# A two-layer graph network on one core: keys in three rows, picks made in PSUM, the scan one pick later

## The chip, the cores and the metric

One NeuronCore of a Trainium2 chip. The metric is the device time of one execution in microseconds (us). Lines (L758) are those of the kernel before; PE is TensorE, DVE VectorE, ACT ScalarE, POOL GpSimd, SP the engine that only issues transfers.

## The reference

```python
h = relu(layernorm(x))                                      # 3125 nodes, 48 features
x = x + (1 + eps) * h + segment_sum(relu(h[src] + edge_attr), dst)      # layer 0
h = relu(layernorm(x))
e = (h[dst] - h[src]) @ theta.T + theta_b + (h @ phi.T + phi_b)[src]
x = x + where(isneginf(m), 0, m)    with m = segment_max(e, dst)        # layer 1
```

There are 103,125 edges, sorted by dst. Both layers are the same three steps for each edge: fetch one row of a node table by src, combine, and reduce over runs of equal dst.

## The kernel before

**Tiling.** The edges lie in 128 partitions of 806 columns. A layer takes them in 26 chunks of T = 31 columns, two buffers deep (s = 0, 1). In a scan over the 31 columns of each feature the segments are reduced; `same` resets it at a new dst.

**Two ways to fetch.** Of the 31 columns POOL fetches G = 15 with one indirect transfer each (L386, L391): `idx` is copied by ACT (L451) once the chunk two before is summed, and the rows land in `gat` (layer 0) or straight in `attr` (layer 1). The other Q = 16 columns go over PE: SP spreads their keys over all partitions (`load_key`, L271), five one-hot tiles of 128 x 2048 are made of them, 0 to 2 by DVE (`onehot_of`, L735), 3 and 4 by ACT in two instructions each (`find_gap`, L477, then `close_gap`, L481), and PE multiplies them with the table (L985). A group is 4 columns, so a chunk has four groups of 5 x 8 = 40 matmuls. A group's result holds five candidate blocks for each edge side by side in PSUM, in one of two slots; `pick` (L758) takes block 0 and then copies blocks 1 to 4 over it, each under its mask (L774). Group n starts once pick n - 2 has read its slot (`psum_read`).

**Order on the engines.** No planner sets it; each queue is written out by hand.
- DVE, `chunk` (L825): one-hot tile 0 of the next chunk, pick 0, copy and scan of the previous chunk (L742, L745), pick 1, tile 1, pick 2, tile 2, the addition of the gathered part (L785, layer 0), pick 3, the addition of the picked part (L790, layer 0). The copy waits for the message of the previous chunk.
- ACT, `chunk` (L535): the gap of tile 3 of the next chunk, `unpack` of the previous chunk's scan into `rows` (L515, waits for the scan), `spread_keep` (L519, into the one scan mask in PSUM, so it cannot come before the scan that reads the old one), half a row count (layer 0, L469 and L471), close of tile 3, gap and close of tile 4; then it waits for this chunk's picks (and the gathers), copies `idx`, writes `msg` (L524) and `mine`, and counts the other half.
- PE: at group 0 of a chunk it waits, tile by tile, for that chunk's one-hot tiles (L971).
- SP: keys two chunks ahead, the store of `rows` (L309), and in layer 0 the load of `attr` two chunks ahead (L286); the last two chunks load 127 partitions at L352, since the last partition has fewer edges.

**The ends.** The last chunk is scanned in two parts of 23 and 8 columns (`CUT`, `TB`). Then row ends are fetched out of `scan_d` (25 indirect transfers, L441), what carries over partitions is added by PE with `fixsel`, and layer 0 goes on to a layernorm, two weight products and the table of layer 1, in six groups of nodes (`NODES`). `fixsel` is selected by POOL (L418), which then also sets two tiles for the weight product.

## Time and profile before

| | |
|---|---|
| median of 3 runs | 1242.59 us (1239.75 to 1246.02) |
| the profiled execution's own time | 1244.56 us |
| its span, first to last instruction | 1242.7 us |
| mean granted clock of TensorE | 0.926 |
| busy: PE, DVE, ACT, POOL | 1046.8, 864.4, 848.0, 922.9 us |
| layer 0: first PE matmul to last | 18 to 578 us |
| between the layers | 578 to 647 us |
| layer 1, then the tail | 647 to 1183 us, to 1242.7 |

The page lists the costliest groups under this heading: `line engine op out<-in xcount | busy, mean ns | idle before, releaser`. The last columns say how long the engine stood idle just before those instructions, and what ended it. Matmuls are pipelined: 283 ns is the length of one, but 160 of them run in 18.36 us. A timeline row is start, length, engine, line, operation, and in brackets the idle time before it. POOL's 0.30 "issue" ahead of each indirect transfer is idle time in which it waited for nothing that the profile shows. The span is 1.9 us shorter than the execution's own time, which is 2.0 us above the median.

### The profile page before, as it was taken

The page shows a single profiled execution, that of the slowest core. Times are in us where ns is not written, and L with a number is a line of the kernel's source. Part 1 is how long each engine was busy: PE and PEld are TensorE (multiplying, and loading weights), DVE is VectorE, ACT ScalarE, POOL GpSimd, SP SyncE. Part 2 cuts the span into 40 slices and gives each one's busy share as a digit, 9 for nine tenths or more (in the row PEclk, how much of TensorE's full clock was granted, in tenths as well). Part 3 has the DMA queues.
Part 4 walks back from the last instruction along what each step waited for, and adds up shares of the span by engine and source line. Part 5 has one row for each costly group of instructions (what it writes and reads, how often), then busy time and mean ns, then how long its engine had stood idle before and what let it go on. Part 6 is the DMA issues. An engine that isn't in the chain of part 4 may idle for free. (4 is left out here: it accounts for less than half of the span.)

```text
span 1242.7 us, 22798 instructions
## 1 busy us (share of the span) xinstructions
PE 1046.8 (84%) x8580; PEld 1022.6 (82%) x8580; DVE 864.4 (70%) x1525; ACT 848.0 (68%) x656; POOL 922.9 (74%) x860
## 2 busy tenths in 40 slices
PE   3989999999989899986469989898989999999940
PEld 3988899888988898885469889898989889989930
DVE  8778686877777686866646677676767677677642
ACT  4877778787867777774444777777777677777720
POOL 4777777777777777777547777777777777777735
PEclk9999999999999999998559999999999999999955
DMA  7234334343424343323121323232323232323212
GB/s 189 66 104 125 107 111 122 100 132 85 148 83 138 94 125 108 99 75 112 33 50 35 100 61 93 67 93 67 92 68 86 74 85 75 100 60 84 46 57 35
DMA packets 60245, 111.31 MB, mean 90 GB/s; under 512 B 29410, under 2 KB 43074, under 8 KB 60224
## 3 DMA queue, kind: packets, MB, share of 16 engines
q1 hardware_dynamic: 33664, 90.58, 20.9%
q0 software_dynamic: 26560, 20.45, 11.2%
q8 instruction: 12, 0.20, 0.1%
q14 instruction: 9, 0.07, 0.0%
HBM read 69.32 MB, written 41.65 MB: 89 GB/s over the span
## 5 line engine op out<-in xcount | busy, mean ns | idle before, releaser
L985 PE MATMUL banks<-parts,onehot 128*128 128x240 f32 x8320 | 1003.4, 283 | 105.7 <-DVE attr L774 42.7
L985 PEld LDWEIGHTS banks<-parts,onehot 128*128 128x128 f32 x8320 | 982.9, 195 | 121.5 <-DVE attr L774 47.3
L391 POOL DMA_INDIRECT gat<-table_d,idx x390 | 433.9, 1112 | 134.5 <-issue 134.5
L391 POOL DMA_INDIRECT attr<-table_d,idx x390 | 417.9, 1072 | 131.4 <-issue 117.3
L524 ACT ACTIVATE msg<-attr 128x1488 f32<-128x1488 f32 (+1 forms) x52 | 154.2, 2965 | 132.7 <-DMA attr<-table_d,idx 117.3
L477 ACT ACTIVATE gap<-keyraw,below 128x2048 f16<-128x2048 f16 x104 | 208.0, 2000 | 3.2 <-issue 0.8
L515 ACT COPY rows<-state 128x1488 f32<-128x1488 f32 (+1 forms) x52 | 152.5, 2932 | 74.8 <-DVE state L745 51.4
L735 DVE TENSOR_SCALAR onehot<-keyraw,level 128x2048 fp32r<-128x2048 f16 x156 | 201.6, 1293 | 0.2
L481 ACT ACTIVATE onehot<-gap 128x2048 fp32r<-128x2048 f16 x104 | 199.3, 1916 | 1.7
L745 DVE TENSOR_TENSOR_SCAN state<-banks,msg 128x1536 f32<-128x1536 f32 x50 | 167.8, 3356 | 1.7
L774 DVE COPY_PREDICATED picked<-mine,banks 128x192 f32<-128x192 uint8 x416 | 156.8, 377 | 14.3
L774 DVE COPY_PREDICATED attr<-mine,banks 128x192 f32<-128x192 uint8 x416 | 156.7, 377 | 14.3
L785 DVE TENSOR_TENSOR attr<-attr,gat 128x720 f32<-128x720 f32 x26 | 30.8, 1184 | 118.9 <-DMA gat<-table_d,idx 110.7
L770 DVE COPY attr<-banks 128x192 f32<-128x192 f32 x104 | 36.3, 349 | 73.0 <-PE banks L985 73.0
L441 POOL DMA_INDIRECT val<-scan_d,end_i x50 | 50.2, 1005 | 34.1 <-issue 30.6
L451 ACT COPY idx<-src_i 128x31 int32 (+1 forms) x52 | 11.2, 217 | 93.5 <-DVE attr L790 90.4
L519 ACT ACTIVATE banks<-same 128x1488 f32 (+2 forms) x52 | 73.1, 1406 | 0.1
L742 DVE COPY msg<-state 128x48 f32<-128x48 f32 x50 | 11.4, 228 | 80.6 <-ACT msg L524 79.8
L770 DVE COPY picked<-banks 128x192 f32<-128x192 f32 x104 | 36.0, 346 | 5.0 <-PE banks L985 4.9
L471 ACT ACTIVATE signed<-banks,node 128x403 bf16<-128x403 f32 x50 | 29.6, 593 | 0.0
L790 DVE TENSOR_TENSOR attr<-attr,picked 128x768 f32<-128x768 f32 (+1 forms) x27 | 25.1, 928 | 0.9
L458 ACT ACTIVATE nstat<-nstat,ln_eps 128x5 f32<-128x5 f32 (+4 forms) x8 | 2.4, 300 | 33.4 <-DVE nstat L694 33.4
(136 smaller groups left out, 266.7 us busy)
## 6 DMA issues: line engine op xcount, KB each, us to landing
scan_d<-rows SPq DMA_DIRECT2D x50, 744.0 KB, 3.3
keyraw<-key_d SPq DMA_DIRECT2D x52, 512.0 KB, 3.7
attr<-in_edge_attr_dram SPq DMA_DIRECT2D x24, 744.0 KB
gat<-table_d,idx POOLq DMA_INDIRECT x390
attr<-table_d,idx POOLq DMA_INDIRECT x390
scan_d<-rows SPq DMA_DIRECT2D x2, 552.0 KB, 2.7
val<-scan_d,end_i POOLq DMA_INDIRECT x50, 2.4
attr<-in_edge_attr_dram SPq DMA_DIRECT2D x1, 738.2 KB
```

The source lines that it names most:

```text
L391: nc.gpsimd.indirect_dma_start(out=to[:, t, :], out_offset=None, in_=table_d[L].ap(), in_offset=bass.IndirectOffsetOnAxis(ap=idx[s][:, t:t ...
L441: nc.gpsimd.indirect_dma_start(out=val[:, a, :], out_offset=None, in_=scan_d[L].ap(), in_offset=bass.IndirectOffsetOnAxis(ap=end_i[:, a:a ...
L477: nc.scalar.activation(gap[:], keyraw[s][:], ACT.Abs, bias=below[:, h:h + 1]).then_inc(gap_made, 1)
L481: nc.scalar.activation(onehot[s][:, h, :], gap[:], ACT.Relu, bias=1.0, scale=-1.0).then_inc(onehot_act[L], 1)
L515: nc.scalar.copy(rows[s][:, t0:t1, :], tile[:, :, 1:t1 - t0 + 1].rearrange("p f t -> p t f")).then_inc(unpacked[L], 1)
L519: nc.scalar.activation(to[:, :, 1:t1 - t0 + 1], same[:, bass.ds(k * T + t0, t1 - t0)].unsqueeze(1).to_broadcast([P, D, t1 - t0]), ACT.Copy ...
L524: nc.scalar.activation(to[:, :, 1:t1 - t0 + 1].rearrange("p f t -> p t f"), attr[s][:, t0:t1, :], ACT.Relu if L == 0 else ACT.Copy).then_i ...
L735: nc.vector.tensor_scalar(onehot[s][:, h, :], keyraw[s][:], level[:, h:h + 1], None, ALU.is_equal).then_inc(onehot_dve[L], 1)
L745: nc.vector.tensor_tensor_scan(state_flat, keep_flat, msg_flat, 0.0, *scan_ops(L)).then_inc(scanned[L], 1)
L770: nc.vector.tensor_copy(to, ps_gat[j % 2][:, 0:n, 0:D]).then_inc(one_picked, 1)
L774: nc.vector.copy_predicated(to, mine[s][:, z - 1, q0:q0 + n].unsqueeze(2).to_broadcast([P, n, D]), ps_gat[j % 2][:, 0:n, z * D:(z + 1) * D ...
L985: last_one = nc.tensor.matmul(ps_gat[j % 2][:, o, 0:Z * D], onehot[s][:, h, q * P:(q + 1) * P], parts[:, h, n, :], start=(h == 0 and o % 2 ...
```

## The change

- **Keys in 3 rows.** A key buffer becomes 3 rows of 684 with a gap of 2 between them (2052 elements, 4 more than before); the one-hot tiles and `gap` stay one run. DVE and ACT read the rows.
- **Picks in PSUM.** Blocks are chosen by three bits in place of four masks: one copy of 2 x 48 features under bit 0, then two of 48; in layer 0 they are written in PSUM and the last instruction adds the result to `attr`, so that `picked` and the additions at L790 go. `pick` 0 of layer 0 now waits for the chunk's `attr` load.
- **PE's columns first.** PE has columns 0 to 15 of a chunk, POOL 16 to 30. The last chunk is cut at 25 and 6 columns; its last 6 gathers count on a semaphore of their own.
- **DVE's order in a chunk.** Pick 0, tile 0, pick 1, scan of the previous chunk, tile 1, pick 2, tile 2, gathered part, pick 3. ACT's order in a chunk is unchanged.
- **127 rows as 112 and 15**, at L352, and the last store of 53 rows as 48 and 5.
- **Moved:** six loads of one dst for each row from SP (between its two table stores) to POOL (ahead of its gathers); `fixsel`'s selection (inside `stitch`, L884) and the two tiles' settings (inside the last chunk) from POOL to DVE; finding the row ends ahead of the last scan. The six groups of nodes end with 4 and 1 tiles in place of 3 and 2. A table's store waits for one of two copies.

```diff
+    KROWS = 3
+    KROW = -(-Q * P // (2 * KROWS)) * 2
+    QW = KROWS * KROW
...
-    CUT = G + 2 * SUB
-    TB = T - CUT
+    TB = 6
+    CUT = T - TB
...
-    NODES = [(h * Z, (h + 1) * Z) for h in range(H - 1)] + [(A - Z, A - 2), (A - 2, A)]
+    NODES = [(h * Z, (h + 1) * Z) for h in range(H - 1)] + [(A - Z, A - 1), (A - 1, A)]
...
+        keyraw = [sb(f"keyraw{s}", [P, KROWS, KROW + 2], F16) for s in range(2)]
+        gap = sb("gap", [P, QW], F16)
+        onehot = [sb(f"onehot{s}", [P, H, QW], F32R) for s in range(2)]
...
-        hT = [gat[g][0:65].rearrange("p t f -> p (t f)")[:, 0:Z * P] for g in range(2)]
...
+        hT = [attr[0][0:65].rearrange("p t f -> p (t f)")[:, g * Z * P:(g + 1) * Z * P] for g in range(2)]
...
+        EVEN = (P - 1) // 16 * 16
...
-        src_pe = src_i[:].rearrange("p (k t) -> p k t", t=T)[:, :, G:T]
+        src_pe = src_i[:].rearrange("p (k t) -> p k t", t=T)[:, :, 0:Q]
...
-                sp.dma_start(keyraw[s][:], key_d.ap()[bass.ds((k * T + G) * P, Q * P)].unsqueeze(0).to_broadcast([P, Q * P])
-                             ).then_inc(key_in[L][s], 16)
+                keys_k = key_d.ap()[bass.ds(k * T * P, QW)].rearrange("(r c) -> r c", r=KROWS)
+                sp.dma_start(keys_of(s), keys_k.unsqueeze(0).to_broadcast([P, KROWS, KROW])).then_inc(key_in[L][s], 16)
...
-                        sp.dma_start(flat[0:P - 1, left * D:T * D],
-                                     attr_head[:, (c * T + left) * D:(c + 1) * T * D]).then_inc(attr_in[s], 16)
+                        for p0, p1 in ((0, EVEN), (EVEN, P - 1)):
+                            sp.dma_start(flat[p0:p1, left * D:T * D],
+                                         attr_head[p0:p1, (c * T + left) * D:(c + 1) * T * D]).then_inc(attr_in[s], 16)
...
+            pool.wait_ge(pads_set, 1)
+            with nc.allow_non_contiguous_dma(reason="one dst of each row"):
+                nc.gpsimd.dma_start(edge_i[0:P - 1, 0:1], dst_rows[:, 0:1]).then_inc(rims_in, 16)
...
-                to = gat[s] if L == 0 else attr[s]
+                to = gat[s][:] if L == 0 else attr[s][:, Q:T, :]
...
-                        in_offset=bass.IndirectOffsetOnAxis(ap=idx[s][:, t:t + 1], axis=0),
-                    ).then_inc(gathered[L][s], 16)
+                        in_offset=bass.IndirectOffsetOnAxis(ap=idx[s][:, Q + t:Q + t + 1], axis=0),
+                    ).then_inc(gathered_end[L] if last and t >= G - TB else gathered[L][s], 16)
...
-                step(nc.gpsimd.tensor_scalar(flag[:, 6:7], flag[:, 6:7], -1.0, None, ALU.add))
-                nc.gpsimd.tensor_scalar(fixsel[:], fixsel[:], flag[:, 6:7], None, ALU.is_equal).then_inc(seg_ready, 1)
+                nc.gpsimd.tensor_scalar(flag[:, 6:7], flag[:, 6:7], -1.0, None, ALU.add).then_inc(seg_ready, 1)
...
-                    pool.wait_ge(summed, CHUNKS + 1)
-                    for g in range(2):
-                        nc.gpsimd.memset(hT[g], 0.0).then_inc(hT_set, 1)
...
-                    act.wait_ge(gathered[1][s], 16 * G * (r + 1))
+                    act.wait_ge(psum_read[1], NS * (k + 1) + 2)
+                    act.wait_ge(gathered[1][s], 16 * (G * r + G - TB))
...
-                last_copy.then_inc(table_ready[1], 1)
+                ps = ps_tab[g % 2][:, 0:(b - a) * 2 * D].rearrange("p (a c f) -> p a c f", a=b - a, c=2)
+                nc.scalar.copy(cen[:, a:b, :], ps[:, :, 0, :]).then_inc(table_ready[1], 1)
+                nc.scalar.copy(hid[:, a:b, :], ps[:, :, 1, :]).then_inc(tab_read, 1)
...
-                    nc.vector.tensor_scalar(onehot[s][:, h, :], keyraw[s][:], level[:, h:h + 1], None, ALU.is_equal
+                    nc.vector.tensor_scalar(onehot[s][:, h, :], keys_of(s), level[:, h:h + 1], None, ALU.is_equal
...
-                    if L == 0 and after_first:
-                        dve.wait_ge(summed, k)
+                    if L == 0:
+                        dve.wait_ge(attr_in[s], 16 * attr_loads(k, r))
...
-                to = picked[:, q0:q0 + n, :] if L == 0 else attr[s][:, G + q0:G + q0 + n, :]
-                nc.vector.tensor_copy(to, ps_gat[j % 2][:, 0:n, 0:D]).then_inc(one_picked, 1)
-                for z in range(1, Z):
+                ps, own = ps_gat[j % 2], attr[s][:, q0:q0 + n, :]
+                def choose(bit, to, a, b, width=1):
+                    return nc.vector.copy_predicated(
+                        to, mine[s][:, bit, q0:q0 + n].unsqueeze(2).to_broadcast([P, n, width * D]),
+                        ps[:, 0:n, a * D:b * D])
+                def done(ins):
                     after[0] += 1
+                    ins.then_inc(one_picked, 1)
                     dve.wait_ge(one_picked, after[0])
-                    nc.vector.copy_predicated(
-                        to, mine[s][:, z - 1, q0:q0 + n].unsqueeze(2).to_broadcast([P, n, D]),
-                        ps_gat[j % 2][:, 0:n, z * D:(z + 1) * D]
-                    ).then_inc(*((one_picked, 1) if z < Z - 1 else (psum_read[L], 1)))
-            def add_gathered(k, s, r):
-                two = isinstance(k, int) and 0 < LAST - k * T < T
-                dve.wait_ge(attr_in[s], 16 * (r + (2 if two else 1)))
-                dve.wait_ge(gathered[0][s], 16 * G * (r + 1))
-                theirs = attr[s][:, 0:G, :]
-                nc.vector.tensor_tensor(theirs, theirs, gat[s][:], ALU.add)
-            def add_picked(k, s, j0=0, j1=NS):
-                dve.wait_ge(psum_read[0], NS * k + j1 + 2)
-                own = attr[s][:, G + SUB * j0:min(G + SUB * j1, T), :]
-                nc.vector.tensor_tensor(own, own, picked[:, SUB * j0:min(SUB * j1, Q), :], ALU.add).then_inc(summed, 1)
+                done(choose(0, ps[:, 0:n, 0:2 * D], 2, 4, 2))
+                if L == 0:
+                    done(choose(1, ps[:, 0:n, 0:D], 1, 2))
+                    done(choose(2, ps[:, 0:n, 0:D], 4, 5))
+                    nc.vector.tensor_tensor(own, ps[:, 0:n, 0:D], own, ALU.add).then_inc(psum_read[0], 1)
+                else:
+                    done(nc.vector.tensor_copy(own, ps[:, 0:n, 0:D]))
+                    done(choose(1, own, 1, 2))
+                    choose(2, own, 4, 5).then_inc(psum_read[1], 1)
+            def add_gathered(k, s, r, t0=0, t1=G):
+                dve.wait_ge(attr_in[s], 16 * attr_loads(k, r))
+                if t0:
+                    dve.wait_ge(gathered_end[0], 16 * (t1 - t0))
+                else:
+                    dve.wait_ge(gathered[0][s], 16 * (G * r + t1))
+                theirs = attr[s][:, Q + t0:Q + t1, :]
+                return nc.vector.tensor_tensor(theirs, theirs, gat[s][:, t0:t1, :], ALU.add)
+            def all_summed(k):
+                dve.wait_ge(psum_read[0], NS * (k + 1) + 2)
+                dve.sem_inc(summed, 1)
...
-            for z in range(1, Z):
-                last_mask = nc.vector.tensor_scalar(mask[:, z - 1, :].rearrange("p (k q) -> p k q", q=Q), block_i, float(z), None, ALU.is_equal)
-            last_mask.then_inc(masks_made, 1)
...
+            step(nc.vector.tensor_scalar(group_i, block_i, 1, None, ALU.logical_shift_right))
+            step(nc.vector.tensor_scalar(bits[0], group_i, 1.0, None, ALU.is_equal))
+            step(nc.vector.tensor_scalar(group_i, block_i, 1, None, ALU.bitwise_and))
+            nc.vector.tensor_scalar(bits[2], block_i, 4.0, None, ALU.is_equal)
+            nc.vector.tensor_scalar(bits[1], group_i, 1.0, None, ALU.is_equal).then_inc(masks_made, 1)
...
+                pick(L, k, s, 0, r)
                 onehot_of(L, k + 1, 1 - s, r + s, range(0, 1))
-                pick(L, k, s, 0)
+                pick(L, k, s, 1, r)
                 scan_chunk(L, k - 1, 1 - s)
-                pick(L, k, s, 1)
                 onehot_of(L, k + 1, 1 - s, r + s, range(1, 2))
-                pick(L, k, s, 2)
+                pick(L, k, s, 2, r)
                 onehot_of(L, k + 1, 1 - s, r + s, range(2, DH))
                 if L == 0:
-                    add_gathered(k, s, r)
-                pick(L, k, s, 3)
-                if L == 0:
-                    add_picked(k, s)
+                    add_gathered(k, s, r).then_inc(added, 1)
+                pick(L, k, s, 3, r)
+                if L == 0:
+                    dve.wait_ge(added, k + 1)
+                    all_summed(k)
...
-                pick(L, k, s, 0)
+                pick(L, k, s, 0, r)
                 scan_chunk(L, k - 1, 0)
-                pick(L, k, s, 1)
-                if L == 0:
-                    add_gathered(k, s, r)
-                    add_picked(k, s, 0, 2)
-                pick(L, k, s, 2)
+                pick(L, k, s, 1, r)
+                if L == 0:
+                    for g in range(2):
+                        nc.vector.memset(hT[g], 0.0).then_inc(hT_set, 1)
+                    for g in range(2):
+                        dve.wait_ge(hT_set, 2 + g)
+                        nc.vector.memset(hT[g][64:65, :], 1.0).then_inc(hT_set, 1)
+                for j in range(2, NS):
+                    pick(L, k, s, j, r)
+                if L == 0:
+                    add_gathered(k, s, r, 0, G - TB).then_inc(added, 1)
+                    dve.wait_ge(added, k + 1)
+                    all_summed(k)
...
-                pick(L, k, s, 3)
-                if L == 0:
-                    add_picked(k, s, 2, 4)
+                if L == 0:
+                    add_gathered(k, s, r, G - TB, G).then_inc(summed, 1)
+                    find_ends()
...
+            def find_ends():
+                dve.wait_ge(row_read, 2 * A + 1)
+                step(nc.vector.tensor_tensor(cum[:], signs[:, 0, :], signs[:, 1, :], ALU.add))
...
+                dve.wait_ge(seg_ready, 1)
+                nc.vector.tensor_scalar(fixsel[:], fixsel[:], flag[:, 6:7], None, ALU.is_equal).then_inc(fixsel_made, 1)
...
+            stitch(0, select_carries)
```

## Rows read from the trace of the kernel before

**Rows 1.** The page, costliest groups of instructions (columns as described above)
```profile
L391 POOL DMA_INDIRECT gat<-table_d,idx x390 | 433.9, 1112 | 134.5 <-issue 134.5
L391 POOL DMA_INDIRECT attr<-table_d,idx x390 | 417.9, 1072 | 131.4 <-issue 117.3
```

**Rows 2.** Instructions of line L391: shortest, median, longest in ns
```profile
L391 POOL DMA_INDIRECT gat<-table_d,idx x390: 940/945/1982, 24.0 to 575.5; - x195
```

**Rows 3.** Timeline, layer 0, around 230 us (start, length in us)
```profile
230.24 1.28 DVE L735 TENSOR_SCALAR onehot<-keyraw,level 128x2048 fp32r<-128x2048 f16 x1
230.63 1.71 POOL L391 DMA_INDIRECT gat<-table_d,idx  x1 [0.30 <-issue]
```

**Rows 4.** Timeline, layer 0, from a pick to ScalarE's last one-hot tile
```profile
201.82 0.35 DVE L770 COPY picked<-banks 128x192 f32<-128x192 f32 x1
202.20 1.60 DVE L774 COPY_PREDICATED picked<-mine,banks 128x192 f32<-128x192 uint8 x4
203.92 0.22 DVE L742 COPY msg<-state 128x48 f32<-128x48 f32 x1
204.17 3.36 DVE L745 TENSOR_TENSOR_SCAN state<-banks,msg 128x1536 f32<-128x1536 f32 x1
216.47 1.92 ACT L481 ACTIVATE onehot<-gap 128x2048 fp32r<-128x2048 f16 x1
239.43 1.17 PE L985 MATMUL banks<-parts,onehot 128*128 128x240 f32 x8 [0.48 <-ACT onehot L481]
```

**Rows 5.** Timeline, layer 1, the same stretch of a chunk
```profile
823.20 3.36 DVE L745 TENSOR_TENSOR_SCAN state<-banks,msg 128x1536 f32<-128x1536 f32 x1
828.49 18.36 PE L985 MATMUL banks<-parts,onehot 128*128 128x240 f32 x160 [2.35 <-DVE attr L774]
834.69 1.93 ACT L481 ACTIVATE onehot<-gap 128x2048 fp32r<-128x2048 f16 x1
```

**Rows 6.** Timeline, pick 0 of chunks 1 and 25, both layers
```profile
51.94 0.35 DVE L770 COPY picked<-banks 128x192 f32<-128x192 f32 x1
...
564.49 0.36 DVE L770 COPY picked<-banks 128x192 f32<-128x192 f32 x1
...
671.42 0.36 DVE L770 COPY attr<-banks 128x192 f32<-128x192 f32 x1 [1.34 <-PE banks L985]
...
1169.26 0.36 DVE L770 COPY attr<-banks 128x192 f32<-128x192 f32 x1 [2.57 <-PE banks L985]
```

**Rows 7.** Groups by line and shape, DVE: one element count against another
```profile
L693 DVE TENSOR_TENSOR hid<-cen 128x240 f32<-128x240 f32 x4 | 1.6, 408 | 0.1
L693 DVE TENSOR_TENSOR hid<-cen 128x720 f32<-128x720 f32 x1 | 0.9, 908 | 0.0
```

**Rows 8.** Timeline, end of each layer
```profile
547.60 0.25 SPq L352 DMA_DIRECT2D attr<-in_edge_attr_dram  x1
...
580.00 8.43 POOL L418 TENSOR_SCALAR fixsel<-fixsel,flag 128x3200 f32<-128x3200 f32 x1
581.32 7.64 DVE L785 TENSOR_TENSOR attr<-attr,gat 128x720 f32<-128x720 f32 x1 [8.28 <-DMA attr<-in_edge_attr_dram]
...
604.04 1.07 POOL L441 DMA_INDIRECT val<-scan_d,end_i  x1 [3.52 <-DMA scan_d<-rows]
...
1188.55 2.95 ACT L524 ACTIVATE msg<-attr 128x1104 f32<-128x1104 f32 x1 [7.36 <-DMA attr<-table_d,idx]
...
1203.01 0.94 POOL L441 DMA_INDIRECT val<-scan_d,end_i  x1 [15.97 <-issue]
```

**Rows 9.** Timeline, start of layer 0: second table's store, first gather
```profile
19.88 0.39 SPq L282 DMA_DIRECT2D table_d<-hid  x1
...
24.04 1.37 POOL L391 DMA_INDIRECT gat<-table_d,idx  x1 [15.97 <-issue]
```

**Rows 10.** By stretch: us, five engines busy, granted clock, DMA
```profile
340.00:580.00 240.00, 216.25 (x1797) 210.34 (x1796) 172.29 (x289) 175.93 (x156) 188.12 (x179) 0.97 0.36 107
960.00:1180.00 220.00, 204.41 (x1714) 202.14 (x1713) 153.52 (x267) 159.92 (x94) 170.95 (x162) 0.96 0.28 74
```

More of the change, by code:

```diff
@@ L174, in gnn_two_layer_kernel @@
         summed = sem("summed")
+        added = sem("added")
         keys_made = sem("keys_made")
@@ L366, in _ @@
                 if b == A:
-                    sp.dma_start(out[(A - 1) * P:N, :], val[0:NT, A - 1, :]).then_inc(out_done, 16)
-            sp.wait_ge(out_done, 16 * (sum(a < A - 1 for a, _ in NODES) + 1))
+                    even = NT // 16 * 16
+                    for p0, p1 in ((0, even), (even, NT)):
+                        sp.dma_start(out[(A - 1) * P + p0:(A - 1) * P + p1, :], val[p0:p1, A - 1, :]).then_inc(out_done, 16)
+            sp.wait_ge(out_done, 16 * (sum(a < A - 1 for a, _ in NODES) + 2))
         @block.gpsimd
```

107 lines of the change are left out of this document (54 added, 53 removed).

## The prediction

> **What bounds the kernel now.** I read the page's costliest groups first, then waits, then timelines of one chunk in each layer. Of 15 gathers a chunk, one takes 1.112 us in layer 0 and 1.072 in layer 1 [rows 1], with 0.30 of idle in front: 21.2 and 20.6 us. From pick 0 of chunk 1 to that of chunk 25, 24 chunks apart, the trace has 512.55 and 497.84 us [rows 6], 21.36 and 20.74 a chunk. So POOL sets both layers. A gather by itself takes 0.945 [rows 2]; the long ones lie beside a one-hot tile of DVE: 1.71 us from 230.63, while the tile of 230.24 runs [rows 3].
>
> The Trainium skill (SBUF — State Buffer, Who interferes with whom) has GpSimd and a two-port instruction of VectorE exclude each other for a whole instruction; the trace agrees with its 1.71.
>
> **The second bound, which the change touches.** In each chunk ACT turns the last scan into rows, spreads the mask, and only then closes tiles 3 and 4 for the next chunk. From the scan's end (207.53) to tile 4's (218.39) are 10.9 us [rows 4]; in layer 1, without the row count, 826.56 to 836.62, 10.1 us [rows 5]. PE's group 0 needs tile 4 for its last 8 matmuls, and already waits 0.48 us for it in layer 0 [rows 4]. The loop now: last 8 matmuls of group 0, pick 0, copy and scan, ACT. Its length in layer 0 is the 22.2 of part 1 less one group of PE, 4.6, so 17.6: it hides under POOL's 21.2.
>
> **Part 1, DVE's order.** The scan moves behind pick 1, which needs all of PE's group 1, and ACT's order stays. The loop is then:
> - 8 matmuls of group 0 and 40 of group 1: 160 run in 18.36 [rows 5], so with the last one's length of 0.28 taken off 0.113 each; 48 x 0.113 + 0.28 = 5.7, and 0.1 to be released at both ends: 5.8;
> - pick 1: 1.8 (part 2);
> - release, copy and scan: from 203.80 (202.20 + 1.60) to 207.53, 3.7 [rows 4];
> - ACT: 10.9 and 10.1.
>
> That is 22.2 us a chunk in layer 0 and 21.4 in layer 1. It is a loop, since group 1 of the next chunk cannot start before tile 4 is there. Against POOL's 21.36 and 20.74 over the 24 chunks: 24 x 22.2 - 512.55 = **+20.3**, 24 x 21.4 - 497.84 = **+15.8**. Behind the scan on DVE stand tile 1, pick 2, tile 2, the gathered part and pick 3; they end ahead of the next pick 0.
>
> **Part 2, the picks.** Now one costs 1.98: 201.82 to 203.80 [rows 4]. An element costs 1.04 ns more: (908 - 408)/480 [rows 7], so a copy of 384 instead of 192 costs 0.40 + 0.20, and with three of 0.40 a pick is 1.8. No row writes predicated copies into PSUM: bounds 1.6 (the long copy at 0.40) and 2.2 (all four dearer by 0.1); I take 1.8, the nearest rows' own sum. The addition at L790 (0.96 us a chunk in layer 0) is gone, from DVE's side road only. Pick 0's new wait for `attr` costs nothing: SP loads it two chunks ahead.
>
> **Part 3, keys in rows.** A tile costs 1.28 now [rows 3], or at 1.04 ns an element 0.16 + 2052 x 0.00104 = 2.3; between these the tiles' cost lies. I take 2.3, the dearer, to test the cover: DVE then has 4 x 1.8 + 3 x 2.3 + 3.7 + 1.0 = 18.8 us in a chunk of 22.2, and pick 0 and tile 0 (4.1) end before group 1 (4.6). Both values give the same time. POOL: between 15 x 1.25 = 18.75 (no collisions) and 21.2, both below the loop. Were the cover gone, the tiles would cost up to 3 us a chunk. ACT's 4 more elements: nothing. The key load in shorter pieces lies a chunk ahead: nothing.
>
> The Trainium skill (VectorE: DVE Perf Modes, What auto-detection actually checks) asks of the two-port mode that the outermost counts of source and destination be even or equal; 3 against one run is neither. By it the tile is 2.3 and POOL free of collisions. No row shows it yet.
>
> **Part 4, head.** SP loses six issues ahead of the second table's store at 19.88; the first gather follows that by 4.2 [rows 9], so it comes up to 3 us earlier. On POOL the six stand in its idle 16 us [rows 9], at 1.25 each 7.5 us. DVE pays 2 us for two dearer tiles, and 0.8 for more mask steps. Pick 0 of chunk 1 no longer waits for chunk 0's gathers: by my count of DVE's list it starts near 48.7 instead of 51.94: **-3.2** (bounds 0 and -5).
>
> **Part 5, end of layer 0.** The 127-row load issued at 547.60 held DVE until 581.32 [rows 8]: it goes. The addition took 7.64 beside POOL's selection of 8.43 [rows 8]: it goes too, and the selection (3200 elements, 1.8 to 3.5 us) lies on DVE while POOL waits for the store. Then from pick 0 of chunk 25: three groups 13.8, two row counts 0.3, pick 3 1.8, first part of the gathered sum 0.6, and from there to the first `val` gather what layer 1 has from 1188.55 to 1203.01, 14.5 [rows 8]. That is 31.0 against 604.04 - 564.49 = 39.55: **-8.5**. The same in layer 1, without 0.9: 30.1 against 33.75: **-3.7**.
>
> **Part 6, between and after.** Three gathers of `val` lie beside tiles of DVE and cost about 2 us of POOL; the sooner store saves 0.1, DVE's dearer tiles and the selection hide under the wait for `val`: **-1.7** (0 to -3). Layer 1's first chunk, by dearer tiles: **+0.3**. Last: one tile less, and 48 rows: **-0.8** (0 to -1.5).
>
> Sum: -3.2 + 20.3 - 8.5 - 1.7 + 0.3 + 15.8 - 3.7 - 0.8 = **+18.2**.
>
> **Part 7, TensorE's clock.** The granted clock is 0.97 and 0.96 in [rows 10]: at 1.2 GHz for (1 - 0.97)/0.5 x 240 = 14 us and 18 us. Over both layers some 60 us, so 30 us of work are lost; today POOL covers them. These stretches come where PE has stood idle. In the new loop PE's longest wait (for tile 4: 2.5 us in layer 0, 1.8 in layer 1; today 2.35 [rows 5]) stands right ahead of the 48 matmuls that are in the loop, so the loss is paid. As often as now is +30; PE stands idle there in every chunk, so I take a quarter more, **+37** (bounds 0 and +85).
>
> **Forecast:** 1242.7 + 18.2 + 37 = 1297.9 of span, where the execution's own time is 1244.56. Put on the median of 1242.59: **1298 us**.
>
> **Rivals.**
> - *The loop does not close; POOL is freed.* If ACT's tiles come in time after all, a chunk costs the most loaded engine's sum, 19.7 and 19.3: -40 and -35, with the other terms -17: 1151 us. For it: 18.75 us of POOL without collisions. Against it: PE's wait for tile 4 in [rows 4], now with 4.6 us more in front. It decides if ACT's stretch falls below 8.4 us. This is the case on the other side: 8%. The port rule of the Trainium skill (SBUF — State Buffer, Who interferes with whom) speaks for it as far as POOL goes.
> - *A slower tile blocks POOL longer.* If a tile of 2.3 us holds POOL to its end, the 0.64 us that a tile costs it now (15 x 0.127/3, from 1.072 - 0.945) becomes 1.65: 18.75 + 5 = 23.7 us a chunk, which decides from 22.2 on. +66 and +71 - 17: 1363 us. For it: an addition with no fast mode was held up by POOL in [rows 8]. 6%.
> - *The clock's stretches fall elsewhere,* or come seldom: 1261 us; counted with the forecast.
> - *The loop is shorter than counted* (picks at 1.6, clock untouched, the ends better by 4 us): 1248 and below. 8%.
> - *The rows change nothing:* tiles stay at 1.28 with their collisions. POOL 21.2, loop 22.2: the time of the forecast. In it.
>
> **Numbers.** About 0.5% (6 us) is what a measurement of this kernel tells from no change. The forecast with all clock losses has 78%; 1151 has 8%, 1363 has 6%, the shorter loop 8%, of which three quarters fall within 0.5% and the rest on both sides. Slower 0.85, same 0.06, faster 0.09. The range takes the clock's bounds nearly whole, 1261 to 1346, and the pick's 10 us on either side: 1258 to 1330 leaves out 2 in 10.
>
> **What would show it.** Right: pick 0 to pick 0 above 22 us in layer 0 and 21.4 in layer 1; PE waiting 2 us or more for L481's tile in each chunk; ACT's `rows` waiting 5 us for the scan; POOL idle for `idx`, its gathers near 0.945; tiles near 2.3; the granted clock at 0.95 or less; no wait for `attr` at the end of layer 0. Wrong: POOL again without a wait, or chunks below 20 us.

## The result, and the profile after

The changed kernel takes **1281.38 us** (median of 4 runs, 1278.53 to 1282.14), against 1243.09 us (4 runs) for the kernel before on the same chip: a ratio of 1.030 (1.027 to 1.032), slower. The profiled execution took 1282.14 us, its span is 1280.2 with a granted clock of 0.93. The forecast was 1298, the range 1258 to 1330.

The costliest groups of the page after, to be read against [rows 1]:

```profile
L1039 PE MATMUL banks<-parts,onehot 128*128 128x240 f32 x8320 | 1005.7, 283 | 122.4 <-ACT onehot L495 82.1
...
L411 POOL DMA_INDIRECT gat<-table_d,idx x390 | 371.5, 952 | 195.7 <-issue 123.9
L411 POOL DMA_INDIRECT attr<-table_d,idx x390 | 368.9, 946 | 197.3 <-issue 111.9
L792 DVE COPY_PREDICATED banks<-mine,banks 128x384 f32<-128x384 uint8 (+1 forms) x416 | 191.0, 459 | 251.5 <-PE banks L1039 239.0
L747 DVE TENSOR_SCALAR onehot<-keyraw,level 128x2052 fp32r<-128x2052 f16 x156 | 364.5, 2337 | 0.1
L529 ACT COPY rows<-state 128x1488 f32<-128x1488 f32 (+1 forms) x52 | 154.4, 2968 | 314.5 <-DVE state L757 222.5
...
L1023 PE MATMUL banks<-dst_c,rowsel 128*128 128x403 f16 x50 | 16.8, 335 | 34.1 <-ACT signed L484 34.1
```

POOL's gathers fell from 1.112 and 1.072 us to 0.952 and 0.946, and yet POOL is idle 196 and 197 us ahead of them where it was 134 and 131. The freed time is waited for. The two large waits are DVE's picks for PE (239 us) and ScalarE's `rows` for DVE's scan (222.5 us in 52 instructions); PE in turn waits 82 us for ScalarE's tiles. PE, DVE and ScalarE wait for one another in a ring: that is a loop. L1023, PE's matmul for the row count, is a wait (34.1 us in 50; 0.0 in the kernel before, whose line for it is L969) that the forecast did not have.

The loop in the timeline of layer 1, from tile 4's release of PE to the next one (start, length, idle time ahead):

```profile
833.37 14.60 PE L1039 MATMUL banks<-parts,onehot 128*128 128x240 f32 x128 [2.07 <-ACT onehot L495]
...
839.16 0.56 DVE L792 COPY_PREDICATED banks<-mine,banks 128x384 f32<-128x384 uint8 x1 [0.46 <-PE banks L1039]
...
840.83 0.22 DVE L754 COPY msg<-state 128x48 f32<-128x48 f32 x1
...
841.09 3.36 DVE L757 TENSOR_TENSOR_SCAN state<-banks,msg 128x1536 f32<-128x1536 f32 x1
...
844.52 2.99 ACT L529 COPY rows<-state 128x1488 f32<-128x1488 f32 x1 [5.94 <-DVE state L757]
...
852.74 1.91 ACT L495 ACTIVATE onehot<-gap 128x2052 fp32r<-128x2052 f16 x1
...
854.70 16.26 PE L1039 MATMUL banks<-parts,onehot 128*128 128x240 f32 x128 [1.98 <-ACT onehot L495]
```

From 833.37: 48 matmuls until pick 1 at 839.16, 5.79 us; pick 1 to 840.83, 1.67; copy and scan until `rows` starts at 844.52, 3.7; ScalarE to the end of its tile at 854.65, 10.1. PE goes on at 854.70: 21.33 us. In front of it stands PE's wait of 1.98 to 2.07 us for tile 4, and now the 48 matmuls behind it are in the loop. The 2.35 us in [rows 5] is about as long, but stands ahead of group 0 and waits for DVE's picks (L774), not for a tile. The same in layer 0:

```profile
211.31 1.35 DVE L792 COPY_PREDICATED banks<-mine,banks 128x384 f32<-128x384 uint8 x3 [1.40 <-PE banks L1039]
...
212.97 0.24 DVE L754 COPY msg<-state 128x48 f32<-128x48 f32 x1
213.24 3.36 DVE L757 TENSOR_TENSOR_SCAN state<-banks,msg 128x1536 f32<-128x1536 f32 x1
...
216.68 2.98 ACT L529 COPY rows<-state 128x1488 f32<-128x1488 f32 x1 [7.51 <-issue]
...
221.77 0.33 PE L1023 MATMUL banks<-dst_c,rowsel 128*128 128x403 f16 x1 [1.44 <-ACT signed L484]
...
225.50 1.91 ACT L495 ACTIVATE onehot<-gap 128x2052 fp32r<-128x2052 f16 x1
...
227.47 5.66 PE L1039 MATMUL banks<-parts,onehot 128*128 128x240 f32 x48 [1.24 <-ACT onehot L495]
```

Pick 1, 1.66 us; copy and scan 3.7; ScalarE from 216.68 to 227.41, 10.7; with 5.8 for PE 22.0 us. But PE's idle time is in two pieces here, 1.44 us for the row count and 1.24 for tile 4.

By stretch (us, busy time of PE, weight loads, DVE, ACT and POOL, granted clock, DMA); the two short ones are neighbouring chunks of layer 1:

```profile
100.00:580.00 480.00, 416.67 (x3532) 404.31 (x3531) 379.50 (x479) 347.93 (x302) 313.62 (x334) 0.99 0.37 109
833.30:854.70 21.40, 18.73 (x160) 18.15 (x160) 16.70 (x21) 15.26 (x11) 13.24 (x14) 1.00 0.29 76
854.70:877.70 23.00, 20.37 (x160) 19.80 (x160) 16.68 (x21) 15.16 (x10) 15.14 (x16) 0.93 0.29 73
700.00:1200.00 500.00, 442.06 (x3618) 429.55 (x3618) 377.08 (x474) 338.22 (x203) 328.07 (x348) 0.96 0.28 74
```

One chunk of 21.40 us at 2.4 GHz throughout, the next of 23.00 at 0.93: 3.4 us of it at 1.2 GHz, beginning in the 48 matmuls. Over the 24 chunks the trace's clock records hold 12 such stretches in layer 1, nearly all in every other chunk, and 5 in layer 0.

Pick 0 of chunks 1 and 25 in each layer, then the first part of the gathered sum and the selection (layer 0) and the first `val` gather, to be read against [rows 6] and [rows 8]:

```profile
49.30 1.35 DVE L792 COPY_PREDICATED banks<-mine,banks 128x384 f32<-128x384 uint8 x3 [1.82 <-PE banks L1039]
```

```profile
582.69 1.35 DVE L792 COPY_PREDICATED banks<-mine,banks 128x384 f32<-128x384 uint8 x3 [3.67 <-PE banks L1039]
...
597.94 0.60 DVE L818 TENSOR_TENSOR attr<-attr,gat 128x432 f32<-128x432 f32 x1
...
608.99 1.88 DVE L966 TENSOR_SCALAR fixsel<-fixsel,flag 128x3200 f32<-128x3200 f32 x1
...
611.69 1.08 POOL L454 DMA_INDIRECT val<-scan_d,end_i  x1 [29.60 <-DMA scan_d<-rows]
```

```profile
678.41 0.56 DVE L792 COPY_PREDICATED banks<-mine,banks 128x384 f32<-128x384 uint8 x1 [2.72 <-PE banks L1039]
```

```profile
1210.84 0.56 DVE L792 COPY_PREDICATED banks<-mine,banks 128x384 f32<-128x384 uint8 x1 [3.71 <-PE banks L1039]
...
1240.73 0.94 POOL L454 DMA_INDIRECT val<-scan_d,end_i  x1 [30.24 <-issue]
```

The eight terms of the forecast (two of them in one line) and the clock, against what was measured. All measured ones are differences of such starts, after minus before, the tail's up to the end of the span, and sum to the 37.5 us by which the span grew:

| stretch | forecast | measured |
|---|---|---|
| head, to pick 0 of chunk 1 | -3.2 | 49.30 - 51.94 = -2.6 |
| layer 0, chunks 1 to 25 | +20.3 and clock | 533.39 - 512.55 = +20.8 |
| end of layer 0 | -8.5 | 29.00 - 39.55 = -10.6 |
| `val` gather to chunk 1 of layer 1 | -1.7 + 0.3 | 66.72 - 67.38 = -0.7 |
| layer 1, chunks 1 to 25 | +15.8 and clock | 532.43 - 497.84 = +34.6 |
| end of layer 1 | -3.7 | 29.89 - 33.75 = -3.9 |
| tail | -0.8 | -0.2 |
| clock, both layers | +37 | in the two layers' lines |

### The profile page after: what moved, and what is told of

It reads as the page before. It is cut to its first block, busy times and chain, and to the rows that moved or that the text cites. A ratio compares the mean times of both kernels' runs of the same rounds, so it can differ in the third digit from the quotient of the medians.

```text
span 1280.2 us, 22790 instructions
## 1 busy us (share of the span) xinstructions
PE 1053.8 (82%) x8580; PEld 1021.5 (80%) x8580; DVE 954.7 (75%) x1297; ACT 840.8 (66%) x656; POOL 802.6 (63%) x861
## 4 chain that ended last, share of the span: by engine, by line
ACT 31%; PE 26%; issue 22%; DVE 16%; POOL 4%; DMA 1%; ACTq 1%; POOLq 0%; DVEq 0%; SPq 0%
PE banks L1039 25%; ACT onehot L495 13%; ACT gap L490 9%; DVE state L757 9%; ACT banks L533 5%; POOL val L454 4%; DVE banks L792 2%; ACT signed L484 2%; DVE attr L792 1%; DVE attr L807 1%; DVE msg L754 1%; ACT rows L529 1%; DMA val<-scan_d,end_i 0%; DMA scan_d<-rows 0%; DVE onehot L747 0%
## 5 line engine op out<-in xcount | busy, mean ns | idle before, releaser
L411 POOL DMA_INDIRECT gat<-table_d,idx x390 | 371.5, 952 | 195.7 <-issue 123.9
L411 POOL DMA_INDIRECT attr<-table_d,idx x390 | 368.9, 946 | 197.3 <-issue 111.9
L792 DVE COPY_PREDICATED banks<-mine,banks 128x384 f32<-128x384 uint8 (+1 forms) x416 | 191.0, 459 | 251.5 <-PE banks L1039 239.0
L747 DVE TENSOR_SCALAR onehot<-keyraw,level 128x2052 fp32r<-128x2052 f16 x156 | 364.5, 2337 | 0.1
L529 ACT COPY rows<-state 128x1488 f32<-128x1488 f32 (+1 forms) x52 | 154.4, 2968 | 314.5 <-DVE state L757 222.5
L490 ACT ACTIVATE gap<-keyraw,below 128x2052 f16<-128x2052 f16 x104 | 208.5, 2005 | 3.4 <-issue 1.6
L495 ACT ACTIVATE onehot<-gap 128x2052 fp32r<-128x2052 f16 x104 | 199.0, 1914 | 1.7
L792 DVE COPY_PREDICATED attr<-mine,banks 128x192 f32<-128x192 uint8 x208 | 78.2, 376 | 7.2
L1023 PE MATMUL banks<-dst_c,rowsel 128*128 128x403 f16 x50 | 16.8, 335 | 34.1 <-ACT signed L484 34.1
L805 DVE TENSOR_TENSOR attr<-banks,attr 128x192 f32<-128x192 f32 x104 | 37.1, 357 | 3.6
L1023 PEld LDWEIGHTS banks<-dst_c,rowsel 128*128 (+1 forms) x50 | 4.9, 97 | 38.4 <-issue 19.3
L818 DVE TENSOR_TENSOR attr<-attr,gat 128x720 f32<-128x720 f32 (+2 forms) x27 | 23.7, 876 | 0.0
L1069 PE MATMUL banks<-carry,fixsel 128*128 128x49 f32 x100 | 21.8, 414 | 0.6 <-DVE carry L952 0.6
```

The source lines that it names most:

```text
L411: nc.gpsimd.indirect_dma_start(out=to[:, t, :], out_offset=None, in_=table_d[L].ap(), in_offset=bass.IndirectOffsetOnAxis(ap=idx[s][:, Q + ...
L490: nc.scalar.activation(gap[:].rearrange("p (r c) -> p r c", r=KROWS), keys_of(s), ACT.Abs, bias=below[:, h:h + 1]).then_inc(gap_made, 1)
L495: nc.scalar.activation(onehot[s][:, h, :], gap[:], ACT.Relu, bias=1.0, scale=-1.0).then_inc(onehot_act[L], 1)
L529: nc.scalar.copy(rows[s][:, t0:t1, :], tile[:, :, 1:t1 - t0 + 1].rearrange("p f t -> p t f")).then_inc(unpacked[L], 1)
L747: nc.vector.tensor_scalar(onehot[s][:, h, :], keys_of(s), level[:, h:h + 1], None, ALU.is_equal).then_inc(onehot_dve[L], 1)
L792: return nc.vector.copy_predicated(to, mine[s][:, bit, q0:q0 + n].unsqueeze(2).to_broadcast([P, n, width * D]), ps[:, 0:n, a * D:b * D])
```

## The experiments

Times are medians; the ratio is to the kernel before, run beside them on the same chip (1246 us each time, 1243 beside the changed kernel). "A chunk" is the mean over 24 chunks, from PE's group 1 of chunk 1 to that of chunk 25. The stretches are those that lie whole between these two points; most are 3.4 us long, a few 6.8.

| run | us | ratio | a chunk, layers 0 and 1 | stretches at 1.2 GHz |
|---|---|---|---|---|
| before | 1243.1 | 1 | 21.41, 20.74 | 8, 9 |
| after | 1281.4 | 1.030 | 22.22, 22.19 | 5, 12 |
| late_scan_before | 1298.1 | 1.042 (1.038 to 1.045) | 22.23, 22.73 | 1, 15 |
| scan_first | 1138.3 | 0.914 (0.911 to 0.917) | 19.65, 18.78 | 1, 0 |
| one_row | 1286.9 | 1.033 (1.030 to 1.037) | 22.20, 22.32 | 6, 13 |
| one_row_scan_first | 1253.7 | 1.005 (1.002 to 1.008) | 21.91, 21.30 | 11, 11 |
| tiles_ahead | 1168.7 | 0.938 (0.935 to 0.941) | 20.63, 19.14 | 3, 0 |
| both_arcs_cut | 1151.9 | 0.926 (0.923 to 0.928) | 20.22, 18.77 | 1, 0 |
| pick1_longer | 1320.5 | 1.060 (1.056 to 1.065) | 22.75, 23.19 | 13, 18 |
| picks23_longer | 1261.7 | 1.013 (1.010 to 1.015) | 22.22, 21.38 | 5, 0 |
| pe_filled | 1263.6 | 1.014 (1.011 to 1.017) | 22.24, 21.38 | 7, 0 |
| row_count_later | 1317.1 | 1.057 (1.055 to 1.060) | 23.73, 22.19 | 22, 12 |
| rows_split_before | 1243.2 | 0.998 (0.9965 to 0.9996) | 21.38, 20.62 | 9, 5 |
| both_ends_before | 1236.8 | 0.993 (0.990 to 0.995) | 21.41, 20.69 | 6, 7 |

**Is it the order, and the order alone?** The kernel before, with the new order:

```diff
-                onehot_of(L, k + 1, 1 - s, r + s, range(0, 1))
                 pick(L, k, s, 0)
-                scan_chunk(L, k - 1, 1 - s)
+                onehot_of(L, k + 1, 1 - s, r + s, range(0, 1))
                 pick(L, k, s, 1)
+                scan_chunk(L, k - 1, 1 - s)
```

> The kernel before with one change: DVE's order in a chunk is that of the changed kernel (pick 0, tile 0, pick 1, scan, tile 1, ...). My theory: the order alone makes the loop. With a pick of 1.98 us it is 22.2 + 0.2 = 22.4 us in layer 0 and 21.6 in layer 1, and the half-clock stretches add 0.2 and 0.9 a chunk as they do in the changed kernel: 24 x (22.6 - 21.36) + 24 x (22.5 - 20.74) = +72 us, about 1315 (1285 to 1325). Rival: the order costs nothing where tiles are short, and the slower kernel comes from the tiles and the picks: 1243 us within 6.

1298 us, inside the range and 4.2% more than before, with short tiles, old picks and old ends. Its timeline in layer 1 shows the same ring, with PE's wait longer still:

```profile
851.91 3.36 DVE L745 TENSOR_TENSOR_SCAN state<-banks,msg 128x1536 f32<-128x1536 f32 x1
...
855.35 3.02 ACT L515 COPY rows<-state 128x1488 f32<-128x1488 f32 x1 [7.83 <-DVE state L745]
...
865.53 4.65 PE L985 MATMUL banks<-parts,onehot 128*128 128x240 f32 x39 [2.81 <-ACT onehot L481]
```

So the order makes the slower kernel, and everything else in the change gives back 17 us. The other way round, the changed kernel with the scan moved forward:

```diff
                 pick(L, k, s, 0, r)
+                scan_chunk(L, k - 1, 1 - s)
                 onehot_of(L, k + 1, 1 - s, r + s, range(0, 1))
                 pick(L, k, s, 1, r)
-                scan_chunk(L, k - 1, 1 - s)
```

> The changed kernel with one move: DVE runs the scan right behind pick 0 again, ahead of tile 0. My theory: the changed kernel is held by a loop through pick 1, the scan, ScalarE's rows and its two tiles (22.0 us a chunk in layer 0, 21.3 to 23.0 in layer 1), and PE's group 1 (4.7 us) is in it only because the scan stands behind pick 1. Moved ahead, the loop is 17.4 and 16.6 us, and a chunk costs the most loaded engine's sum, 19.7 in layer 0 and 19.2 in layer 1: 24 x (22.22 - 19.7) + 24 x (22.18 - 19.2) = 132 us less than 1281, so about 1150 (1140 to 1185). Rival 1: the longer tiles or the picks in PSUM make the chunk long: still above 1260. Rival 2: POOL bounds it as before, 21.4 and 20.7 a chunk: about 1225.

1138.3 us, just below the range that I had given, 8.6% below the kernel before and 11% below the changed one. **This version beats both kernels.** The page and the windows of its two layers:

```profile
L411 POOL DMA_INDIRECT gat<-table_d,idx x390 | 385.1, 987 | 128.8 <-issue 122.7
L411 POOL DMA_INDIRECT attr<-table_d,idx x390 | 368.3, 944 | 131.1 <-issue 117.6
```

```profile
100.00:510.00 410.00, 392.85 (x3442) 387.50 (x3441) 368.15 (x464) 342.93 (x295) 313.41 (x318) 1.00 0.42 125
640.00:1060.00 420.00, 408.69 (x3589) 404.27 (x3588) 374.79 (x469) 344.35 (x202) 317.51 (x337) 1.00 0.32 88
```

The clock is at 2.4 GHz throughout and PE is busy 96 and 97% of the stretch. A chunk of layer 1 is POOL's sum, 15 x (0.944 + 0.30) = 18.7 of 18.78 us; PE works 18.2 of it and waits 0.5 for a pick. A chunk of layer 0 takes 19.4 us from the third on (the first takes 25.3, which the mean of 19.65 holds). POOL sets it too: it has nothing but the 0.3 us of issue between its gathers, 15 x (0.99 + 0.30) = 19.4, while PE works 18.6 and waits 0.8 for a pick. What makes layer 0's chunk longer than layer 1's is one gather that meets DVE's addition of the gathered part:

```profile
303.57 0.90 DVE L818 TENSOR_TENSOR attr<-attr,gat 128x720 f32<-128x720 f32 x1
303.65 1.63 POOL L411 DMA_INDIRECT gat<-table_d,idx  x1 [0.30 <-issue]
```

It begins 0.08 us behind the addition's start, ends 0.81 behind its end, and takes 1.63 us instead of 0.94. That this one gather is the difference between the layers is read from the trace; no run took the addition away.

**What are the rows worth?** The keys in one row, once in the changed kernel and once with the scan moved forward as well:

```diff
-    KROWS = 3
+    KROWS = 1
```

> The changed kernel with the keys in 1 row of 2048 instead of 3 of 684, nothing else. My theory: tiles go back to 1.28 us and POOL's gathers to 1.07 to 1.11 us beside them, but the loop through pick 1 and the scan has neither in it: 1281 us within 6. Rival: the longer tiles (1.05 us each, three a chunk) are in the loop and are the cause of the slower kernel: up to 3 us a chunk less, 1210 to 1243.

> Both moves at once: the scan behind pick 0 and the keys in 1 row, the rest of the changed kernel as it is. My theory: POOL, with its gathers at 1.07 to 1.11 us beside short tiles, bounds the chunk again at 21.2 and 20.6 us: the kernel before less the ends, 1243 - 17 = about 1226 (1215 to 1235). Against the run that only moves the scan, 75 us are then what the rows are worth once the loop is short. Rival: the rows are worth nothing, and it equals the run that only moves the scan.

In the changed kernel (1286.9 against 1281.4) the rows are worth nothing within 6 us: tiles of 1.31 us and gathers of 1.106 and 1.075 give the same chunk as tiles of 2.34 and gathers of 0.95. With the loop short they are worth 115 us (1253.7 against 1138.3), not the 75 that I expected, and 1253.7 lies above the range of 1215 to 1235: I missed by taking the gathers' old price of 1.07 to 1.11. It was

```profile
L411 POOL DMA_INDIRECT gat<-table_d,idx x390 | 449.9, 1153 | 128.3 <-issue 125.9
L411 POOL DMA_INDIRECT attr<-table_d,idx x390 | 431.5, 1106 | 131.1 <-issue 116.7
```

and the timeline says why:

```profile
338.81 1.26 DVE L747 TENSOR_SCALAR onehot<-keyraw,level 128x2048 fp32r<-128x2048 f16 x1
338.96 1.93 POOL L411 DMA_INDIRECT gat<-table_d,idx  x1 [0.30 <-issue]
...
341.19 1.84 POOL L411 DMA_INDIRECT gat<-table_d,idx  x1 [0.30 <-issue]
...
341.64 1.28 DVE L747 TENSOR_SCALAR onehot<-keyraw,level 128x2048 fp32r<-128x2048 f16 x1
```

A gather that begins 0.15 us behind a short tile's start (338.96 against 338.81) ends at 340.89, 0.82 us behind the tile's end at 340.07; one that began 0.45 ahead of a tile (341.19) ends 0.11 behind it. Here a tile costs its gather 0.89 and 0.84 us on average, before the change 0.71 and 0.66: the price of a collision hangs on where in the gather the tile begins. In the kernel before, `late_scan_before`, `one_row` and this run nearly all lengthened gathers end 0.12 or 0.81 us behind their tile, and a gather that began over 0.5 us ahead of a tile was not lengthened but in a few cases. That the order of DVE's work shifts the mix is an inference from these four averages.

**Which arc holds the loop?** ScalarE closes tiles 3 and 4 first and takes the scan's rows behind them; the scan stays behind pick 1:

```diff
                 find_gap(L, n, 1 - s, r + s, DH)
-                if not first:
-                    unpack(L, k, 1 - s, r + s - 1, state[1 - s])
-                spread_keep(L, k, keep)
-                if L == 0 and not first:
-                    count_row(k - 1, 0)
                 if not first:
                     act.wait_ge(groups_done[L], NS * k)
                 close_gap(L, 1 - s, DH)
...
                     close_gap(L, 1 - s, h)
+                if not first:
+                    unpack(L, k, 1 - s, r + s - 1, state[1 - s])
+                spread_keep(L, k, keep)
+                if L == 0 and not first:
+                    count_row(k - 1, 0)
```

> The changed kernel, scan still behind pick 1, with ScalarE's order changed: it closes tiles 3 and 4 for the next chunk ahead of the last scan's rows, the spread mask and the first half of the row count, in the time in which it waited for the scan (7.5 us). My theory: the loop needs two arcs, the scan behind pick 1 on DVE and the tiles behind the scan on ScalarE; cutting the second one frees it as cutting the first did (1138 us with the scan behind pick 0). So 19.4 and 18.8 us a chunk, about 1140 (1130 to 1165). Rival: the late scan itself costs DVE or the rows' store the time, whatever ScalarE does first: 1240 or more.

1168.7 us: the loop is gone, as expected, but the time lies above the range. Layer 1 gives 19.14 a chunk; layer 0, with 20.63, shows what is late next. ScalarE's first half of the row count now stands last, and PE waits for it:

```profile
273.80 0.34 PE L1023 MATMUL banks<-dst_c,rowsel 128*128 128x403 f16 x1 [1.37 <-ACT signed L484]
```

With both moves:

> The changed kernel with both moves: DVE's scan behind pick 0 and ScalarE's tiles 3 and 4 ahead of the rows. My theory: one cut frees the loop and the second gives nothing more, since PE's groups (19.0 us) and POOL's gathers (18.75) bound the chunk: 1138 within 6. Rival: the row count's wait of PE, which cost the kernel with the tiles ahead 1.5 us a chunk in layer 0, shows here too: about 1160.

1151.9 us, between theory and rival. Layer 1 is as with the scan alone (18.77), layer 0 is 0.6 us a chunk longer (20.22 against 19.65), with PE again waiting for the row count (12.9 us in all). Cutting the second arc costs; the scan alone is the better cut. Why layer 0 alternates there between 18.9 and 21.2 us a chunk was not settled.

**Is pick 1 in the loop, and are picks 2 and 3 outside?** One predicated copy doubled, in pick 1 or in picks 2 and 3:

```diff
                 done(choose(0, ps[:, 0:n, 0:2 * D], 2, 4, 2))
+                if j in (1,):
+                    done(choose(0, ps[:, 0:n, 0:2 * D], 2, 4, 2))
```

> The changed kernel with one instruction doubled in pick 1 alone: the copy of 2 x 48 features under bit 0 is done twice (0.56 us and 0.04 to be released). My theory: pick 1 is in the loop in each of 25 chunks of two layers, so 50 x 0.60 = +30 us, about 1311 (1300 to 1318). Rival: the loop isn't through pick 1, and DVE's side road takes it: 1281 within 6.

> The same instruction doubled in picks 2 and 3 instead (1.2 us a chunk). My theory: these stand behind the scan, off the loop, and wait for PE's groups anyway: 1281 within 6. Rival: DVE's load sets the chunk: +60 us.

Pick 1 is in it: 39 us for 0.6 us in 50 chunks (1320.5, just above the range), of which 30 are the instruction. The rest goes with more stretches at 1.2 GHz (13 and 18 instead of 5 and 12). The second run missed its expectation of 1281 and surprised me: **1.2 us more work in each chunk made the kernel 20 us faster.** The loop did not move (22.22 in layer 0; 21.38 in layer 1, where the undisturbed chunk was 21.3), but all 12 stretches of layer 1 are gone. PE in layer 1, ahead of group 0 and ahead of that group's last 8 matmuls, which need tile 4:

```profile
842.67 4.23 PE L1041 MATMUL banks<-parts,onehot 128*128 128x240 f32 x32 [1.10 <-DVE attr L792]
...
848.29 1.96 PE L1041 MATMUL banks<-parts,onehot 128*128 128x240 f32 x15 [1.39 <-ACT onehot L495]
```

Its idle time is in two pieces of 1.1 and 1.4 us, where the changed kernel has 0.48 and 1.98.

**What does the clock cost?** PE does 16 matmuls that nobody reads while it waits for tile 4, in layer 1 alone:

```diff
+                        if L == 1 and j == 0 and h == H - 1 and not first:
+                            for n in range(16):
+                                nc.tensor.matmul(banks[:, 7, 0:Z * D], onehot[s][:, 0, 0:P], parts[:, 0, 0, :],
+                                                 start=True, stop=True)
```

> The changed kernel; in layer 1 alone PE does 16 matmuls more (1.8 us), whose result nobody reads, in group 0 of each chunk in which it now waits 2.0 us for tile 4. My theory: every other chunk of layer 1 costs 23.0 instead of 21.3 us because TensorE falls to 1.2 GHz for 3.4 us after it stood idle there; without the idle time these stretches go and each chunk costs 21.3: 24 x (22.18 - 21.35) = 20 us less, about 1261 (1257 to 1267), and layer 0 as it was. Rival: the stretches come from something else and return at the same distance: 1281 within 6, or a few us more where a filler runs at 1.2 GHz.

1263.6 us, as expected: 18 us less. The wait is filled (1.96 us of matmuls, 0.29 of idle time behind), no stretch is left in layer 1, and every chunk takes 21.3 or 21.4:

```profile
827.24 1.96 PE L1034 MATMUL banks<-parts,onehot 128*128 128x240 f32 x16
...
829.48 14.60 PE L1043 MATMUL banks<-parts,onehot 128*128 128x240 f32 x128 [0.29 <-ACT onehot L495]
```

The other way, in layer 0: the second half of the row count is put behind group 0 of the next chunk, so that PE's two waits become one.

```diff
...
-                    if L == 0 and not first and j in (1, NS - 1):
+                    if L == 0 and not first and j == 0 and not second:
+                        find_row(k - 2, 1)
+                    if L == 0 and not first and (j == 1 or (j == NS - 1 and isinstance(k, int) and k == CHUNKS - 1)):
                         find_row(k - 1, int(j > 1))
...
```

> The changed kernel; in layer 0 PE does the second half of the row count behind group 0 of the next chunk instead of behind group 3. There it waited 1.4 us for ScalarE in each chunk, and this wait split PE's idle time in two (1.4 and 1.7 us). My theory: that split is why layer 0 has only 5 stretches at 1.2 GHz where layer 1 has 12. With one wait of about 3 us ahead of tile 4, layer 0's chunks cost 22.0 with a stretch in every other one or in each, as layer 1's do: 24 x 0.9 to 24 x 1.7 = 20 to 40 us more, about 1305 (1295 to 1325), and the granted clock of 100 to 580 us falls from 0.99 to 0.96 or less. Rival: layer 0 has few stretches for another reason: 1281 within 6.

1317.1 us, inside the range. PE now waits 2.6 to 2.7 us in one piece, the clock of layer 0 falls from 0.99 to 0.93, and the 24 chunks hold 22 stretches:

```profile
236.20 1.81 PE L1039 MATMUL banks<-parts,onehot 128*128 128x240 f32 x8 [2.62 <-ACT onehot L495]
```

```profile
100.00:580.00 480.00, 418.75 (x3295) 405.43 (x3294) 352.07 (x447) 320.73 (x281) 290.11 (x308) 0.93 0.35 104
```

A chunk of layer 0 went from 22.22 to 23.73 us: 0.3 is the row count's matmul, which now lies in the loop (not in my sum), the rest is the clock.

**What is the end of layer 0 worth?** In the kernel before, first the split of the 127 rows alone:

```diff
-                        sp.dma_start(flat[0:P - 1, left * D:T * D],
-                                     attr_head[:, (c * T + left) * D:(c + 1) * T * D]).then_inc(attr_in[s], 16)
+                        for p0, p1 in ((0, 112), (112, P - 1)):
+                            sp.dma_start(flat[p0:p1, left * D:T * D],
+                                         attr_head[p0:p1, (c * T + left) * D:(c + 1) * T * D]).then_inc(attr_in[s], 16)
...
```

> The kernel before with one change: the loads of attr for 127 rows at the end of layer 0 go out as 112 and 15 rows. My theory: the wait of 8.28 us for attr at the end of layer 0 goes, and most of the selection's collision with the addition behind it stays: 1243 - 8 = about 1235 (1232 to 1239). Rival: the wait hides behind something that takes as long, the last picks or the selection of 8.43 us on POOL: 1243 within 3.

2.6 us (0.5 to 4.4 by the interval of the ratio), not 8: the expectation failed and its rival holds, and the trace shows the wait's successor.

```profile
578.94 0.95 DVE L787 TENSOR_TENSOR attr<-attr,gat 128x720 f32<-128x720 f32 x1 [6.16 <-DMA gat<-table_d,idx]
...
581.69 8.43 POOL L419 TENSOR_SCALAR fixsel<-fixsel,flag 128x3200 f32<-128x3200 f32 x1
583.40 6.80 DVE L755 COPY msg<-state 128x48 f32<-128x48 f32 x1 [1.12 <-ACT msg L525]
```

DVE no longer waits for `attr` but for the last gathers (6.16 us instead of 8.28), and its addition (0.95 us) is over before POOL's selection begins. But that selection of 8.43 us now meets the first DVE instruction that starts after it, a copy of 48 elements, which takes 6.80 us and ends 0.08 us behind it. So the selection moves to DVE too, behind the last scan:

```diff
...
-                nc.gpsimd.tensor_scalar(fixsel[:], fixsel[:], flag[:, 6:7], None, ALU.is_equal).then_inc(seg_ready, 1)
+            def select_carries():
+                dve.wait_ge(seg_ready, 1)
+                nc.vector.tensor_scalar(fixsel[:], fixsel[:], flag[:, 6:7], None, ALU.is_equal).then_inc(fixsel_made, 1)
...
```

> The kernel before with two changes: the 127 rows as 112 and 15, and the selection on DVE behind the last scan instead of on POOL. The split alone gave 2.5 us of the 8.28 us of its wait: POOL's selection (8.43 us) then held DVE's copy of the last states for 6.80 us instead of the addition for 7.64. My theory: the two edits are worth something only together; with the selection gone that copy takes 0.2 us, so 6.6 us less than the split alone, a ratio of 0.993 to before, 1236 us beside 1243 to 1246 (9 us less, 7 to 11). Rival: what DVE gains is taken by the selection now on its own list (1.88 us) or by the store of the rows: less than 4 us from before.

A ratio of 0.993, as expected (1236.8 us, 9 less than before). The copy takes 0.23 us, and the selection 1.88 in DVE's idle time:

```profile
583.68 0.23 DVE L755 COPY msg<-state 128x48 f32<-128x48 f32 x1 [1.12 <-ACT msg L525]
...
594.22 1.88 DVE L919 TENSOR_SCALAR fixsel<-fixsel,flag 128x3200 f32<-128x3200 f32 x1
```

## Why the forecast came out as it did, point by point

- **What bounds the kernel before.** POOL, as forecast, shown by runs of the changed kernel with its order taken back: with the loop short and the gathers still beside short tiles the kernel stays at POOL's 21.9 and 21.3 us a chunk, and with both repaired it falls to 19.65 and 18.78.
- **Part 1, the loop.** Shown, by the order alone in the kernel before and by the order taken back in the changed one. The sum was 22.2 and 21.4 us, measured 22.0 and 21.3 in chunks without a stretch at 1.2 GHz: PE 5.8 as counted, pick 1 1.67 for 1.8, copy and scan 3.7, ScalarE 10.7 to 10.9 and 10.1.
- **Part 2, the picks.** 1.67 us instead of 1.8, within the bounds. Predicated copies into PSUM cost no more than the nearest rows; the wide one takes 0.56 us, where 0.60 was forecast.
- **Part 3, the rows.** Tiles 2.34 us, gathers 0.946 to 0.952, no time in this kernel: shown by `one_row`. By the rule of the Trainium skill (VectorE: DVE Perf Modes, What auto-detection actually checks) three outermost rows against one run allow no two-port mode; the trace agrees, with 2337 ns here and 1306 for a tile of 2048 in one row. The rival in which a slow tile blocks POOL longer is out: in layer 1 no gather lasted above 0.957 us. Its price was also added up wrongly: 24 x 23.7 - 512.55 is +56, not +66, which makes it 1353 and not 1363.
- **Part 4, the head.** -2.6 for -3.2, within its bounds; no run took it apart.
- **Part 5, the ends.** -10.6 for -8.5 and -3.9 for -3.7. The first term was mis-sized by 2 us: 0.7 of them lie ahead of the end of the first part of the gathered sum (15.9 us from pick 0, forecast 16.5), 1.3 behind it (13.2 us to the gather, forecast 14.5 after layer 1's rows); why was not found. In the kernel before, the split alone gave 2.6 and both edits 9; the selection alone was not run.
- **Part 6.** -0.7 for -1.4 and -0.2 for -0.8, both within their bounds.
- **Part 7, the clock. This is the term that was mis-sized:** +37 was forecast. Measured by the layers' distance from undisturbed chunks it is (22.22 - 22.0) x 24 = 5 us in layer 0 and 19 us in layer 1 (532.4 less the 513.2 of the run with PE filled), 24 in all. The reason given, that PE stands idle ahead of the loop's matmuls and the loss is paid there, holds in layer 1: divided by the 8 and 9 stretches of the kernel before, +37 is 17 and 20, so that layer 1 came out as forecast and the whole miss is layer 0's. The quarter that the forecast put on top of "as often as now" was a guess, and its fit in layer 1 is luck. For layer 0 the step took PE's wait of 2.5 us for tile 4 in layer 0 as one piece. It overlooked that the row count's second matmul waits for ScalarE (1.44 us) between group 3 and group 0, so that only 1.2 to 1.7 were left for tile 4. `row_count_later` makes the wait whole, and has the stretches that the forecast counted on. Two of the signs named in the forecast failed with it: PE waits 2 us for the tile in layer 1 alone, and a granted clock of 0.95 or less came in neither layer (0.99 and 0.96), though the whole span has 0.93.
- **The rival on the other side,** POOL freed and the loop not closed, was given 1151 us if the loop were not there. It was there; with the scan moved forward the same kernel takes 1138.

The forecast's eight terms add up to +18.5, not +18.2. Of the 18 us between its span and the measured one, the clock has 12, the loops 5 (24 x 0.2, layer 0) and the end of layer 0 2, less the 2 by which head, between and tail fell short of their gains.

## What to carry to other kernels

Before an operation is moved in one engine's order, write down the ring that it belongs to with the durations of the trace, through every engine until it comes back to itself, and count what the move puts into it: here 4.6 us of a PE group turned a ring that was hidden into the bound, and that hid a gain of 115 us that the same change had made elsewhere. A change that repairs one bound and lengthens another is to be taken apart; the same change without its new order of DVE's work is worth 8.6%. And a wait that goes is worth only the distance to the next one on that engine: look for what will stand in the same place before its time is counted.
